# Three score banks in a ring, exponentials one head at a time, and a third bank for the maxima

**Profile.** The page is one execution under the profiler, slowest core; times in us unless marked ns, Lnnn a source line. Parts: engine busy times, 40 slices in busy tenths (PEclk is TensorE's granted clock), DMA queues, the critical chain, the costliest instruction groups (busy, mean ns, idle before and its releaser), DMA issues.

```text
span 1076.0 us, 31141 instructions
## 1 busy us (share of the span) xinstructions
PE 889.8 (83%) x11038; PEld 596.2 (55%) x11039; DVE 664.4 (62%) x1468; ACT 459.9 (43%) x787; POOL 323.9 (30%) x313
## 2 busy tenths in 40 slices
PE   2998676999998999989898677875299769999992
PEld 1564332444444454544445556765189658888882
DVE  5662476867675767667681266675656526666662
ACT  1331201554544455545558343433144325555551
POOL 4110000010101010100101225453377716677766
PEclk9999795999999999989999765656589979999997
DMA  5648600012121213131300396222243275566652
GB/s 166 190 146 197 216 2 2 25 50 46 45 66 40 57 34 73 35 74 33 75 3 4 99 313 201 92 68 79 100 158 123 107 258 85 100 105 117 114 94 25
DMA packets 106118, 102.66 MB, mean 95 GB/s; under 512 B 12403, under 2 KB 95552, under 8 KB 105872
## 3 DMA queue, kind: packets, MB, share of 16 engines
q1 hardware_dynamic: 90384, 83.65, 27.1%
q0 software_dynamic: 15616, 17.36, 9.0%
HBM read 46.93 MB, written 47.06 MB: 87 GB/s over the span
## 4 chain that ended last, share of the span: by engine, by line
PE 69%; DVE 13%; issue 8%; DMA 3%; POOL 2%; SPq 2%; ACT 2%; DVEq 0%; ACTq 0%; POOLq 0%
PE banks L1448 13%; PE banks L1238 10%; PE banks L1461 6%; PE banks L1191 6%; DVE mx L726 5%; PE banks L1161 4%; PE banks L1187 4%; PE banks L1213 3%; PE banks L1192 3%; PE banks L1388 3%; PE banks L1401 2%; PE banks L1363 2%; PE banks L1428 2%; PE banks L1211 2%; SPq L551 2%
## 5 line engine op out<-in xcount | busy, mean ns | idle before, releaser
L726 DVE TENSOR_REDUCE mx<-banks 128x1 f32<-128x320 f32 (+2 forms) x576 | 290.2, 526 | 97.1 <-PE banks L1192 46.5
L1031 ACT ACTIVATE probs<-banks 128x640 f32<-128x640 f32 (+1 forms) x288 | 213.2, 775 | 216.3 <-PE banks L1219 156.2
L1448 PE MATMUL banks<-xT,w_hi 128*128 128x256 f16 x896 | 160.6, 278 | 3.5 <-ACT xT L1101 1.4
L1238 PE MATMUL banks<-probs,v 128*32 128x128 f32 (+2 forms) x3840 | 153.4, 275 | 2.3 <-issue 1.4
L1448 PE MATMUL banks<-xT,w_lo 128*128 128x256 f16 x448 | 124.3, 278 | 0.0
L386 POOL DMA_DIRECT2D q_stack<-mT x32 | 17.4, 550 | 349.3 <-DVE mT L742 349.1
L1191 PE MATMUL banks<-k_stack,q_stack 128*64 128x128 f16 x768 | 95.7, 247 | 13.3 <-DVE mx L726 7.8
L1238 PEld LDWEIGHTS banks<-probs,v 128*32 128x32 f32 x3840 | 82.6, 110 | 40.3 <-issue 13.8
L1448 PEld LDWEIGHTS banks<-xT,w_hi 128*128 (+1 forms) x896 | 89.1, 99 | 17.4 <-issue 4.9
L1192 PE MATMUL banks<-k_stack,q_stack 128*64 128x192 f16 (+1 forms) x768 | 97.2, 252 | 0.0
L1191 PEld LDWEIGHTS banks<-k_stack,q_stack 128*64 128x64 f16 x768 | 43.5, 108 | 88.4 <-DVE mx L726 36.2
(11 more groups left out here) (185 smaller groups left out, 1545.1 us busy)
## 6 DMA issues: line engine op xcount, KB each, us to landing
slots<-blank SPq DMA_DIRECT2D x10, 1060.0 KB, 14.7
w_raw<-in_w_all SPq DMA_DIRECT2D x9, 768.0 KB, 5.4
k_stack<-qk_parts SPq DMA_DIRECT2D x96, 64.0 KB, 2.2
q_stack<-qk_parts SPq DMA_DIRECT2D x96, 64.0 KB, 2.1
blk_rows<-slots SPq DMA_DIRECT2D x20, 265.0 KB, 3.1
w_raw<-slots SPq DMA_DIRECT2D x20, 265.0 KB, 3.3
v_rows<-v_out SPq DMA_DIRECT2D x16, 272.0 KB, 4.0
v<-v_rows SPq DMA_DIRECT2D x8, 544.0 KB, 4.5
```

What stands on the lines that cost most here:

```text
L726: nc.vector.tensor_reduce(mx[:, pair, col:col + 1], WORK[r][:, 0:width], AX.X, ALU.max).then_inc(work_used[r], 1)
L1031: nc.scalar.activation(probs[q % 3][:, 2 * p:2 * p + 2, 0:width], ST[p][:, :, 0:width], ACT.Exp, scale=SCALE).then_inc(exped[p], 1)
L1238: last = nc.tensor.matmul(PO[32 * k:32 * k + 32, bank, at:at + tokens.stop - tokens.start], V[hf][:, which, key_tile, h * VW:h * VW + 32], ...
L1448: last = nc.tensor.matmul(ps[:, base + r, GROUP * m:GROUP * m + GROUP], w[:, e, which, c, P * m:P * m + P], (x_lo if lo else x_hi)[r][:, c ...
```

**Timings so far.**

| what | value |
|---|---|
| time, median of 3 runs (lowest to highest) | 1072.93 us (1066.18 to 1073.18) |
| the profiled execution: its time / its span | 1077.69 us / 1076.0 us |
| mean granted TensorE clock | 0.885 of full speed |
| busy over the span: PE, DVE, ACT | 889.8, 664.4, 459.9 us |
| 240 to 300 us (units with slots), of 60.0 us: PE, DVE, ACT busy | 55.27, 43.91, 30.94 us, granted clock 1.00 |
| 560 to 600 us (the last unit, no slots), of 40.0 us: PE, DVE, ACT busy | 34.08, 6.56, 31.20 us, granted clock 1.00 |

**Task.**

```python
x = x + attn(layernorm(x))        # the part that the change touches
x = x + xattn(layernorm(x), ctx)  # 77 keys of context
x = x + moe(layernorm(x))         # 8 experts, top 2, and a shared expert

# attn, per batch and head; q, k, v are [1024, 16], in 16 blocks of 64 tokens
# blocks 0 and 15 of the queries: softmax over all 1024 keys
# block 1: keys of blocks 0, 1, 2, 15;  block 14: keys of blocks 0, 13, 14, 15
# the others (i): keys of blocks 0, i-1, i, i+1, 15
scores = q_block @ k_chosen.T * 0.25
ctx = softmax(scores) @ v_chosen
```

**Change tried.** The four score banks, two for each pair, become three used in turn by head: head number 4q + h of a unit goes to bank (4q + h) mod 3. ScalarE's exponential takes one head per instruction, and one semaphore counts heads. The fourth bank becomes a third bank for the slots, which take the three in turn; the transpositions stay in bank 6. Two banks of the one-time product for the second attention are renumbered.

```diff
-R0_MAX, R1_MAX = MAX_SLOTS // 2, MAX_SLOTS // 2
-R0_FIRST, R0_ROUND = R0_MAX + 1, R0_MAX + 5
+WORK_BANKS, SCORE_BANKS = 3, 3
+MAX_EACH = MAX_SLOTS // WORK_BANKS
+R0_FIRST, R0_ROUND = MAX_EACH + 1, MAX_EACH + 5
+UNIT_EXPS = 4 * UNIT_STEPS
...
-    return (pair, j // 2, j % 2, j % 2) if j < 4 else (pair, j - 2, None, j % 2)
+    return (pair, j // 2, j % 2, i % WORK_BANKS) if j < 4 else (pair, j - 2, None, i % WORK_BANKS)
...
-        ST = [ps[:, 0:2, :], ps[:, 2:4, :]]
+        ST = [ps[:, i, :] for i in range(SCORE_BANKS)]
         PO = ps[:, 4:6, :]
-        WORK = [ps[:, 6, :], ps[:, 7, :]]
+        WORK = [ps[:, i, :] for i in (6, 7, 3)]
...
 # ScalarE, unit
                         act.wait_ge(st_full[p], UNIT_STEPS * R + q + 1)
                         if p == 0:
                             act.wait_ge(pv_done[q % 3], UNIT_STEPS // 3 * R + q // 3)
-                        nc.scalar.activation(probs[q % 3][:, 2 * p:2 * p + 2, 0:width], ST[p][:, :, 0:width],
-                                             ACT.Exp, scale=SCALE).then_inc(exped[p], 1)
+                        for h in (2 * p, 2 * p + 1):
+                            nc.scalar.activation(probs[q % 3][:, h, 0:width], ST[(4 * q + h) % SCORE_BANKS][:, 0:width],
+                                                 ACT.Exp, scale=SCALE).then_inc(exped, 1)
...
 # TensorE, scores
-                wait_apart(pe, exped[p], UNIT_STEPS * R + q)
+                at = 4 * q + 2 * p
+                before = UNIT_EXPS * R + at - (SCORE_BANKS - 2)
+                if not isinstance(before, int) or before > 0:
+                    wait_apart(pe, exped, before)
                 t = max(step - 1, 0)
-                heads = [(Kst[hf][rows, 2 * g + p, :], Qst[hf][rows, k, 2 * g + p, :], ST[p][:, k, :])
+                heads = [(Kst[hf][rows, 2 * g + p, :], Qst[hf][rows, k, 2 * g + p, :], ST[(at + k) % SCORE_BANKS])
                          for k, rows in enumerate((slice(0, BOTH), slice(64, 64 + BOTH)))]
...
 # TensorE, values
-                for p in range(2):
-                    pe.wait_ge(exped[p], UNIT_STEPS * R + q + 1)
+                pe.wait_ge(exped, UNIT_EXPS * R + 4 * q + 4)
...
 # VectorE and TensorE, unit
-                uses = Uses([R0_BEFORE + R0_ROUND * R, R1_MAX + R1_ROUND * R])
+                uses = Uses([R0_BEFORE + R0_ROUND * R] + [MAX_EACH + MAX_EACH * R] * (WORK_BANKS - 1))
```

More of the change, by code:

```diff
@@ L35 @@
 MAX_SLOTS = HH * STEPS
-R0_MAX, R1_MAX = MAX_SLOTS // 2, MAX_SLOTS // 2
-R0_FIRST, R0_ROUND = R0_MAX + 1, R0_MAX + 5
+WORK_BANKS, SCORE_BANKS = 3, 3
+MAX_EACH = MAX_SLOTS // WORK_BANKS
+R0_FIRST, R0_ROUND = MAX_EACH + 1, MAX_EACH + 5
 R0_BEFORE = R0_FIRST - 2
-R1_ROUND = R1_MAX
+UNIT_EXPS = 4 * UNIT_STEPS
 PAIRS = HH // 2
@@ L68, in max_part @@
     pair, j = divmod(i, 2 * STEPS)
-    return (pair, j // 2, j % 2, j % 2) if j < 4 else (pair, j - 2, None, j % 2)
+    return (pair, j // 2, j % 2, i % WORK_BANKS) if j < 4 else (pair, j - 2, None, i % WORK_BANKS)
 def work0_uses(ahead, what, j=0):
     def maxima(step):
-        return -(-TAKEN_BY[step + 1] // 2) if ahead else 0
+        return -(-TAKEN_BY[step + 1] // WORK_BANKS) if ahead else 0
     shift = int(bool(ahead))
-    return {"prior_out1": maxima(PRIOR_OUT_AT + j) + j + 1, "shift": R0_MAX + 3, "out0": maxima(OUT_AT + j) + shift + j + 3, "out1": j + 5}[what]
+    return {"prior_out1": maxima(PRIOR_OUT_AT + j) + j + 1, "shift": MAX_EACH + 3, "out0": maxima(OUT_AT + j) + shift + j + 3, "out1": j + 5}[what]
 def need(engine, sem, value):
@@ L225, in program @@
         stack_in, v_in, m_in = [sems(f"stack_in{i}_", 2) for i in range(2)], sems("v_in", 2), sems("m_in", 2)
-        st_full, exped, pv_done = sems("st_full", 2), sems("exped", 2), sems("pv_done", 3)
+        st_full, exped, pv_done = sems("st_full", 2), sem("exped"), sems("pv_done", 3)
         ot_full, rcp_made = sem("ot_full"), sem("rcp_made")
-        work_full, work_used = sems("work_full", 2), sems("work_used", 2)
+        work_full, work_used = sems("work_full", WORK_BANKS), sems("work_used", WORK_BANKS)
         dve_step, att_free = sem("dve_step"), sems("att_free", 2)
@@ L327, in __init__ @@
             def __init__(self, base, ahead_of=0):
-                self.base, self.n, self.ahead_of = base, [0, 0], ahead_of
+                self.base, self.n, self.ahead_of = base, [0] * WORK_BANKS, ahead_of
             def next(self, bank):
@@ L539, in load_unit @@
                     if again:
-                        sp.wait_ge(exped[1], UNIT_STEPS * (2 * b + hf - 2) + STEPS * (g + 1))
+                        sp.wait_ge(exped, UNIT_EXPS * (2 * b + hf - 2) + 4 * STEPS * (g + 1))
                         for e in range(2):
@@ L731, in shift @@
                 dve.wait_ge(work_used[0], uses.base[0] + uses.n[0])
-                dve.wait_ge(work_used[1], uses.base[1] + uses.n[1])
+                for r in range(1, WORK_BANKS):
+                    dve.wait_ge(work_used[r], uses.base[r] + uses.n[r])
                 nc.vector.tensor_tensor(mx[:, :, 0:2], mx[:, :, 0:2], mx[:, :, BLOCKS_OF_64:BLOCKS_OF_64 + 2], ALU.max).then_inc(dve_step, 1)
@@ L767, in first @@
             def first():
-                uses = Uses([0, 0])
+                uses = Uses([0] * WORK_BANKS)
                 for i in range(MAX_SLOTS):
@@ L1047, in first @@
                 for m in range(CHUNKS):
-                    nc.scalar.copy(G[:, m, :], ps[:, 2 + m, 0:BATCH * KEYS])
+                    nc.scalar.copy(G[:, m, :], ps[:, 2 - m, 0:BATCH * KEYS])
                 nc.scalar.copy(g0[:], ps[0:1, 0, 0:BATCH * KEYS]).then_inc(gv_kept, 1)
@@ L1288, in keys_and_values @@
                     for c in range(CHUNKS):
-                        last = nc.tensor.matmul(ps[:, 2 + m, 0:BATCH * KEYS], xw[0][:, c, P * m:P * m + P], KcT[:, c, :], start=(c == 0), stop=(c == 1))
+                        last = nc.tensor.matmul(ps[:, 2 - m, 0:BATCH * KEYS], xw[0][:, c, P * m:P * m + P], KcT[:, c, :], start=(c == 0), stop=(c == 1))
                     if m < CHUNKS - 1:
@@ L1299, in first @@
             def first():
-                uses = Uses([0, 0], ahead_of=1)
+                uses = Uses([0] * WORK_BANKS, ahead_of=1)
                 others = keys_and_values()
@@ L1314, in unit @@
                 R = 2 * b + hf
-                uses = Uses([R0_BEFORE + R0_ROUND * R, R1_MAX + R1_ROUND * R], ahead_of=1)
+                uses = Uses([R0_BEFORE + R0_ROUND * R] + [MAX_EACH + MAX_EACH * R] * (WORK_BANKS - 1), ahead_of=1)
                 if not prior:
```

**Forecast.** The prediction took TensorE, busy 55.27 of 60.0 us in fixed order, to bound the units with slots. Stalls of 31 us plus 6 us in the last unit minus 14 us saved gave +23 us: 1095 us, range 1074 to 1114.

**After the run.** Change in run time: +3.7%.

The changed kernel takes 1113.82 us (median of 4 runs, 1110.4 to 1118.78) against 1073.06 us for the kernel before (4 runs, 1066.18 to 1081.4). The ratio is 1.0374, with a 95% interval of 1.0326 to 1.0422: slower by 40.8 us. The profiled execution has a span of 1108.7 us and a mean granted TensorE clock of 0.887.

What follows compares the result with a forecast made beforehand.

Steps and rivals of the forecast that it cites:

- That the second pair would wait for the first exponential between the pairs, and nowhere across steps: Units with slots: pair 1 waits for pair 0's first exponential, one slot between; across a step that exponential is long done.
- The size of those stalls, 98 x 0.2 + 28 x 0.4 = 31 us: Seven units with slots: pair 1 starts later, 0.2 us in 98 narrow steps, 0.4 us in 28 wide: 31 us lost.
- The 0.2 us for a narrow step: Between pairs: start at 311.0 instead of 310.72, 0.3 us late, taken as 0.2 since other steps already lose some.
- That the third slot bank would save some 14 of 19.0 us of slot waits: TensorE's waits for VectorE to empty a slot bank or bank 6, 19.0 us: a third bank saves about 14 us.
- That the last unit would lose 6 us: Last unit, ScalarE busy 31.20 of 40.0 us: 36 more instructions of 0.12 us plus tighter order add about 6 us.
- The strongest way to the other side: Stalls fall within VectorE waits, the third bank's 19 us come in full: 1058 us; faster by over 1% had chance 0.13.
- The sum: Whole kernel: 31 + 6 - 14 = +23 us, 1095 us; chance of slower by over 1% was 0.70.

**Why the prediction held in its direction and range, and which terms were mis-sized.**

**The main cause.** With three banks for the scores, TensorE can start the scores of the second pair of a step only when the first exponential of the first pair is done; with four banks it needed only exponentials of the pair before that. TensorE's order is fixed, and only one slot of other work lies between the two pairs. With four score banks and two slot banks, changing only the number that TensorE waits for, from the older exponential to the newer one, raised the time from 1077.64 to 1145.77 us, by 68.1 us (by 6.2% of the kernel before, 1.0034 to 1.0658, when each is taken against it in its own series, some 67 us). A third bank for the slots gives back 30.2 us of that (with it 1113.82 us, without it 1143.98 us). The exponentials by head cost 2.3 us (1077.64 against 1075.35 us for the kernel before in the same series), which can't be told from nothing. Together that is 68.1 - 30.2 + 2.3 = +40.2 us, and +40.8 us were measured. The sum has to come close, since its steps lead from the one kernel to the other; what it adds is that the step from four banks with the tight wait to three banks, left out of it, is nearly nothing (1145.77 against 1143.98 us).

**That the second pair would wait for the first exponential between the pairs, and nowhere across steps.** Right. In the seven units with slots TensorE waits 42.2 + 14.7 = 56.9 us for exponentials, in 92 narrow and 25 wide cases, nearly one for each of 98 and 28 steps.

**The size of those stalls, 98 x 0.2 + 28 x 0.4 = 31 us.** Too small. Read in isolation, with two slot banks and exponentials by head in both kernels, four score banks against three, the seven units grew from 396.2 to 440.1 us, by 44 us. The 0.2 us for a narrow step was taken from the delay against the old start of the second pair. But a part of that old start was a wait for a slot bank: in the narrow step that it was read from, the slot between the pairs began 0.35 us after the scores (310.10 to 310.45), as its weight load waited 0.21 us for VectorE, where with the third bank it begins after 0.26 us (327.25 to 327.51). The third bank takes that wait away, and the stall then shows in full, 0.46 us on average (42.2 us in 92 cases).

**That the third slot bank would save some 14 of 19.0 us of slot waits.** Too small as well: it is worth 30.2 us. The stage of the first 72 slots alone became 9.5 us shorter, from 180.0 to 170.5 us at the first exponential, and in the seven units the bank saves 17.3 us. The forecast counted only the time in which the slots' matmuls stood still. Their weight loads, which the profile lists apart as PEld, waited far longer for VectorE to take the maxima out of a bank (whole kernel, who waited: us, times). Before:

```profile
  PEld banks L1191: 36.2, 127
  PEld banks L1189: 18.7, 48
  PEld banks L1187: 11.6, 26
```

After:

```profile
  PEld banks L1194: 8.7, 29
  PEld banks L1192: 4.9, 11
  PEld banks L1190: 3.5, 7
```

That is 66.5 us before and 17.1 us after, where the matmuls' own waits for the maxima are 16.6 and 4.2 us. Not all of it is lost time, as weight loads overlap the matmuls ahead of them, but the starts show a loss where no matmul wait is listed. Two neighbouring slots begin 0.30 us apart with two slot banks and 0.16 us with three (timelines of TensorE with three score banks, first with two slot banks, then the changed kernel):

```profile
578.77 0.25 PE L1194 MATMUL banks<-k_stack,q_stack 128*64 128x128 f16 x2
...
579.07 0.25 PE L1194 MATMUL banks<-k_stack,q_stack 128*64 128x128 f16 x2
```

```profile
553.39 0.25 PE L1194 MATMUL banks<-k_stack,q_stack 128*64 128x128 f16 x2
...
553.55 0.23 PE L1194 MATMUL banks<-k_stack,q_stack 128*64 128x128 f16 x2
```

In these two steps the way from the scores of the second pair to those of the next step takes 2.29 us with two slot banks (577.04 to 579.33) and 2.13 us with three (551.66 to 553.79); 98 narrow steps of 0.16 us make an estimate of 15.7 us, most of the 17.3 us. Between the pairs the third bank gives nothing, 0.97 us in both kernels: there it only turns a wait for the slot into a wait for the exponential (38.2 us in the seven units without it, 56.9 us with it).

**That the last unit would lose 6 us.** This is the step that failed: the term was mis-sized by more than three times. The prediction took most of it from ScalarE's 36 extra instructions, 0.12 us each, left some 2 us for the tighter order of TensorE, and had no term for the clock. The exponentials by head alone, with four score banks, made the unit 34.0 us long where it had been 31.9. In the changed kernel the unit grew by 20.4 us, from 31.9 to 52.3 us, and giving it four score banks again took the whole kernel from 1113.82 to 1094.59 us. Two things add up in it.

The first is the dependence itself, with no slot at all between the pairs to cover it. At the full clock the two pairs start 0.96 us apart, with 0.64 us of that idle (timeline of the changed kernel):

```profile
608.34 0.30 PE L1219 MATMUL banks<-q_stack,k_stack 50*64 50x256 f16 x4
...
609.30 0.30 PE L1219 MATMUL banks<-q_stack,k_stack 50*64 50x256 f16 x4 [0.64 <-ACT probs L1034]
...
610.37 0.30 PE L1219 MATMUL banks<-q_stack,k_stack 50*64 50x256 f16 x4
```

A narrow step thus takes 2.03 us (608.34 to 610.37). Before, two such steps took 2.89 us, or 1.45 us each, as ScalarE worked nearly without a gap (timeline of the kernel before):

```profile
578.28 2.53 ACT L1031 ACTIVATE probs<-banks 128x640 f32<-128x640 f32 x4 [0.37 <-PE banks L1219]
...
581.17 2.53 ACT L1031 ACTIVATE probs<-banks 128x640 f32<-128x640 f32 x4 [0.36 <-PE banks L1219]
```

With 14 narrow steps that is an estimate of about 8 us.

The second is the clock. TensorE had stood still for 0.79 and 1.48 us, with only 0.41 and 0.76 us matmul groups in between, when its granted clock fell. The longer wait came about as the copy of an output group (L1023) sat in ScalarE's queue between the exponentials. From there on the matmuls are slow, four of 512 columns taking 0.64 us where they took 0.41 us, until the clock is back at 1.00 from 602 us. It falls again at 618.72 us, behind a wait of 1.49 us with the next such copy ahead of it, and stays low to the end of the unit (timeline of the changed kernel, the first fall):

```profile
591.86 0.41 PE L1217 MATMUL banks<-q_stack,k_stack 50*64 50x512 f16 x4 [0.79 <-ACT probs L1034]
592.20 0.76 PE L1243 MATMUL banks<-probs,v 128*32 128x128 f32 x24
593.05 0.41 PE L1217 MATMUL banks<-q_stack,k_stack 50*64 50x512 f16 x4
593.28 1.02 ACT L1023 COPY oT<-banks 128x1024 f32<-128x1024 f32 x1
594.18 1.12 ACT L1034 ACTIVATE probs<-banks 128x512 f32<-128x512 f32 x2
594.95 0.64 PE L1217 MATMUL banks<-q_stack,k_stack 50*64 50x512 f16 x4 [1.48 <-ACT probs L1034]
```

At the lower level a narrow step takes 2.97 us (exponentials at 630.80 and 633.77) instead of 2.03 us, 0.94 us more. For the eight narrow steps at that level this makes an estimate of 7.5 us; some 5 us of the 20.4 us are left for the wide steps, the copies of the output and the exponentials by head, and no run divides them. That the tight wait goes with the low clock is shown by seven kernels, with one profile of each: the unit's clock was 0.68, 0.70, 0.70 and 0.51 in the four with the tight wait in it, and 0.90, 0.90 and 1.00 in the three without it. It does not explain every fall: in the two kernels at 0.90, with four score banks in this unit and exponentials by head, the clock went down to 0.50 as well, but for some 7 us in all, where it was there for 31 to 58 us with the tight wait (estimates from the means). What starts a fall stays open; that the clock stays low so much longer is what the tight wait brought. The Trainium skill says in "TensorE: Matmul & The Clock Gate", section "A second HAM failure mode: psum-queue depth-cycling", that a kernel which cycles through PSUM banks can stand still for moments between groups of matmuls often enough for the clock to swing between its two levels; by that section, the trace of this unit agrees, with a granted clock of 1.00 from 604 to 615 us and of 0.50 from 621 to 643 us.

**The strongest way to the other side, that the new stalls would fall where TensorE waited for VectorE anyway.** It did not come true: the matmuls' waits for VectorE fell by 13.9 us (23.2 to 9.3), those for ScalarE rose by 55.3 us in the same stretch (3.8 to 59.1).

**The sum.** Forecast were +31 +6 -14 = +23 us, with a time of 1095 us; measured were +40.8 us and 1113.82 us, 0.2 us inside the top of the range of 1074 to 1114. All three terms had the right sign and were too small. That the time still fell into the range was luck in part: the gain was underrated as well as the cost.

**What to carry to other kernels.**

When a ring of buffers is made shorter, ask for every use which use it now waits for, and how much work in the engine's own order lies between the two: here 0.97 us of scores, signal and exponential stood against one slot of 0.26 us. Where other work fills a part of the gap, only the rest is lost (0.46 us per narrow step in the units with slots), so look at the last unit by itself, where that work has run out (0.64 us). And where an engine's clock falls as it stands still often, a stall costs more than its own length: here some 8 us of stalls in the last unit went with about as much again in slower matmuls (both are estimates). And count the waits of the weight loads beside those of the matmuls when you price a bank: the matmuls' list had a quarter of them (16.6 against 66.5 us).

**What the runs showed that was not expected.**

A third slot bank was worth 30.2 us, although the recorded waits of TensorE's matmuls for the two slot banks and the transpositions were only 23.2 us before the change; the slots' weight loads had waited 66.5 us for VectorE.

With three slot banks two neighbouring slots start 0.16 us apart on TensorE, while scores or products follow a slot after 0.24 to 0.26 us, so moving one slot into a gap of 0.5 us saved only 0.13 us per step. The Trainium skill says in "TensorEngine Tiling (Array Packing)", section "Key Properties", that a change of the tiling mode drains TensorE; slots and scores are tiled differently (128x64 against 50x64 in the profile's rows), and by that rule the trace agrees, with about 0.1 us more where they follow each other; no run here measures it by itself.

With two slots instead of one between the pairs of the other units, the last unit ran at a mean granted clock of 0.51 and was 59.1 us long, against 52.3 us at 0.68 in the changed kernel, with the same instructions in it. Why it stayed lower there is open.

All eight banks are in use in the changed kernel, three for scores, two for the output and three for slots. The Trainium skill gives the eight in "PSUM — Partial Sum Buffer", section "Specifications (TRN2)". Four score banks with three slot banks, which the cost of the tight wait (68.1 us) and the worth of the third slot bank (30.2 us) together ask for, would need one more, or an output bank given up; this was not tried.
